# A matrix read in blocks from memory: each block a solid stretch, or each partition's chunks side by side

**Profile.** The page is one execution under the profiler, slowest core; times in us unless marked ns, Lnnn a source line. Parts: engine busy times, 40 slices in busy tenths (PEclk is TensorE's granted clock), DMA queues, the critical chain, the costliest instruction groups (busy, mean ns, idle before and its releaser), DMA issues.

```text
span 74.9 us, 922 instructions
## 1 busy us (share of the span) xinstructions
PE 52.2 (70%) x298; PEld 19.2 (26%) x298; DVE 45.6 (61%) x51; ACT 2.4 (3%) x5; POOL 35.8 (48%) x37
## 2 busy tenths in 40 slices
PE   0000899966939859499395893976939859999930
PEld 0000233602213123032130321302303123547920
DVE  4400882946919559197393882946919559879350
ACT  6000000000000000000000000000000000003020
POOL 6100752916609358094390762916709358891000
PEclk9999999999999999999999999999999999999999
DMA  1999999999999999999999999999999999999502
GB/s 17 363 408 451 413 413 439 456 422 439 431 431 413 431 431 448 422 431 439 431 413 413 422 439 448 422 431 439 431 413 413 418 428 404 411 390 393 183 0 70
DMA packets 3457, 29.05 MB, mean 388 GB/s; under 512 B 384, under 2 KB 896, under 8 KB 1792
## 3 DMA queue, kind: packets, MB, share of 16 engines
q1 hardware_dynamic: 3312, 28.97, 92.4%
q10 hardware_dynamic: 144, 0.07, 0.3%
HBM read 28.90 MB, written 0.13 MB: 388 GB/s over the span
## 4 chain that ended last, share of the span: by engine, by line
DMA 63%; PE 29%; SPq 2%; DVE 1%; issue 1%; DVEq 0%
DMA ring<-packed_dram 63%; PE products L156 25%; PE by_row L164 4%; SPq L129 1%; SPq L131 1%; DVE scale L248 0%; DVE result L257 0%; SPq L135 0%; DVE positive L240 0%; DVE inverse L242 0%; DVEq L247 0%; DVEq L239 0%
## 5 line engine op out<-in xcount | busy, mean ns | idle before, releaser
L156 PE MATMUL products<-ring 128*64 128x512 f32 x168 | 44.9, 620 | 19.5 <-DMA ring<-packed_dram 19.5
L210 DVE TENSOR_TENSOR lane_acc<-ring,lane_acc 128x1024 f32<-128x1024 f32 (+1 forms) x36 | 37.8, 1051 | 23.4 <-DMA ring<-packed_dram 22.6
L277 POOL TENSOR_TENSOR pool_acc<-ring,pool_acc 128x512 f32<-128x512 f32 x24 | 30.6, 1276 | 30.6 <-DMA ring<-packed_dram 29.7
L156 PEld LDWEIGHTS products<-ring 128*64 128x64 f32 x168 | 13.6, 141 | 50.0 <-DMA ring<-packed_dram 28.9
L156 PE MATMUL products<-shrinking 128*64 128x512 f32 x18 | 4.9, 601 | 0.0
L210 DVE TENSOR_TENSOR lane_acc<-shrinking,lane_acc 128x1024 f32<-128x1024 f32 x3 | 3.7, 1229 | 0.7 <-DMA shrinking<-packed_dram 0.4
L277 POOL TENSOR_TENSOR pool_acc<-shrinking,pool_acc 128x512 f32<-128x512 f32 x3 | 3.8, 1270 | 0.5 <-DMA shrinking<-packed_dram 0.3
L164 PE MATMUL by_row<-tail 128*64 128x65 f32 x80 | 3.4, 224 | 0.0
L164 PEld LDWEIGHTS by_row<-tail 128*64 128x64 f32 x80 | 3.1, 138 | 0.3 <-DMA tail<-packed_dram 0.3
L266 ACT COPY turned_in<-products 128x256 f32<-128x256 f32 x2 | 0.6, 376 | 66.5 <-PE products L156 66.5
L156 PEld LDWEIGHTS products<-shrinking 128*64 128x64 f32 x18 | 1.9, 136 | 2.1 <-DMA shrinking<-packed_dram 0.8
(11 more groups left out here) (13 smaller groups left out, 3.0 us busy)
## 6 DMA issues: line engine op xcount, KB each, us to landing
ring<-packed_dram SPq DMA_DIRECT2D x11, 2016.0 KB, 10.6
ring<-packed_dram SPq DMA_DIRECT2D x1, 1440.0 KB, 6.6
shrinking<-packed_dram SPq DMA_DIRECT2D x1, 1152.0 KB, 12.8
tail<-packed_dram SPq DMA_DIRECT2D x4, 288.0 KB, 16.2
shrinking<-packed_dram SPq DMA_DIRECT2D x1, 864.0 KB, 14.6
ring<-packed_dram SPq DMA_DIRECT2D x1, 576.0 KB, 3.6
shrinking<-packed_dram SPq DMA_DIRECT2D x1, 576.0 KB, 15.5
tail<-packed_dram SPq DMA_DIRECT2D x1, 160.0 KB, 16.6
```

The lines of the kernel that those rows point to most:

```text
L156: return nc.tensor.matmul(products[DIM * tile:DIM * (tile + 1), :], chunk[:, 0:DIM], chunk[:, DIM:], start=False, stop=False, skip_group_c ...
L210: nc.vector.tensor_tensor(lane_acc[:, 0:lanes, :], chunks, lane_acc[:, 0:lanes, :], ALU.add).then_inc(vector_added, 1)
L277: nc.gpsimd.tensor_tensor(pool_acc[:, :], chunk, pool_acc[:, :], ALU.add).then_inc(pool_added, 1)
```

**Timings so far.**

| what | value |
| --- | --- |
| median of 3 runs | 76.77 us (76.68 to 76.78) |
| profiled execution, its own time | 76.7 us |
| profiled execution, span | 74.9 us |
| TensorE matmul busy | 52.2 us, 70% of the span |
| VectorE busy | 45.6 us, 61% |
| GpSimd busy | 35.8 us, 48% |
| DMA queue of the loads and of one store | 28.97 MB, 92.4% of 16 engines' span |
| granted TensorE clock | 1.0 throughout |

**Task.**

```python
def _L0_rec_ref(inputs, embeddings):          # inputs (512, 12500), embeddings (12500, 64), float32
    out = jnp.matmul(inputs, embeddings)
    s = jnp.sum(inputs, axis=-1, keepdims=True)
    out = jnp.where(s > 0, out / s, jnp.zeros_like(out))
    return out
```

**Change tried.** The host now lays the packed matrix out as 128 rows, one for each partition, each with that partition's 98 chunks of 576 floats one after another. A load takes the same stretch of columns from all 128 rows. Before, each load read one contiguous block of memory. The buckets that a partition gets differ from before; the sizes and the order of the loads do not.

```diff
-    def rows_of(first, chunks):
-
-        return packed[bass.ds(first, chunks * P), :].rearrange("(p c) f -> p c f", c=chunks)
+    def chunks_from(first, chunks):
+
+        return packed[:, bass.ds(first * WIDTH, chunks * WIDTH)].rearrange("p (c f) -> p c f", f=WIDTH)
...
-                sp.dma_start(ring[:, 0, first:first + n], rows_of(first * P, n)).then_inc(slot_loaded[0], 16)
+                sp.dma_start(ring[:, 0, first:first + n], chunks_from(first, n)).then_inc(slot_loaded[0], 16)
...
-                sp.dma_start(ring[:, s], rows_of(s * CHUNKS * P, CHUNKS)).then_inc(slot_loaded[s], 16)
+                sp.dma_start(ring[:, s], chunks_from(s * CHUNKS, CHUNKS)).then_inc(slot_loaded[s], 16)
...
-                                 rows_of((r * SLOTS + s) * (CHUNKS * P), CHUNKS)).then_inc(slot_loaded[s], 16)
+                                 chunks_from((r * SLOTS + s) * CHUNKS, CHUNKS)).then_inc(slot_loaded[s], 16)
...
-                             rows_of(RING_END + first * P, n)).then_inc(shrinking_loaded[i], 16)
+                             chunks_from(RING_END // P + first, n)).then_inc(shrinking_loaded[i], 16)
...
-                at = SHRINKING_END + c * P
-                sp.dma_start(tail[:, c, 1:], packed[at:at + P, :]).then_inc(tail_loaded[c], 16)
-            at = TAIL_END - P
+                at = (SHRINKING_END // P + c) * WIDTH
+                sp.dma_start(tail[:, c, 1:], packed[:, at:at + WIDTH]).then_inc(tail_loaded[c], 16)
+            end = TAIL_END // P * WIDTH
+            at = end - WIDTH
...
-            sp.dma_start(tail[:, TAIL - 1, 1:1 + cut], packed[at:at + P, 0:cut]).then_inc(last_loaded[0], 16)
-            sp.dma_start(tail[:, TAIL - 1, 1 + cut:], packed[at:at + P, cut:]).then_inc(last_loaded[1], 16)
+            sp.dma_start(tail[:, TAIL - 1, 1:1 + cut], packed[:, at:at + cut]).then_inc(last_loaded[0], 16)
+            sp.dma_start(tail[:, TAIL - 1, 1 + cut:], packed[:, at + cut:end]).then_inc(last_loaded[1], 16)
...
     packed[:BUCKETS, DIM:] = np.asarray(r_inputs).T
+    packed = packed.reshape(P, TAIL_END // P * WIDTH)
```

**Predicted.** The prediction took the kernel to be bound by its loads, with TensorE setting the end only behind the last ring load. It summed 76.77 us + 0 for the new addresses = 76.8 us, range 76.2 to 78.0 us.

**Outcome.** About level: a run takes 0.47% more time than it did.

The changed kernel took 77.16 us (median of 18 runs, 76.90 to 77.43), the kernel before 76.76 us beside it (18 runs, 76.65 to 77.72): a ratio of 1.0047, 95% interval 1.0031 to 1.0062. That is 0.4 us lost, small but clear of the noise. Now and then an execution takes over 1.5% longer than the others of its kernel; the medians and ranges hold such executions, the ratios and their intervals do not. The profiled execution of the changed kernel took 77.28 us with a span of 75.5 us; that of before took 76.7 us with 74.9 us. This pair is 0.58 us apart, more than the medians, so the sizes read from the two traces are somewhat too large for the typical run; their place is what counts.

The account below looks back on a forecast made before the run.

Parts of the forecast that it names:

- What bounds the kernel: Whole kernel: loads bind it, DMA engines 0.99 to 1.02 busy; TensorE sets the end only behind the last ring load, 60.83 us.
- Same packets, same rate in the stream: All loads: runs stay 16,128 bytes per seven chunks, 3457 packets expected; engines already full, at 422 to 435 GB/s.
- the 1792: DMA packets of all loads: of 3457 expected, 1792 were said to be between 2 and 8 KB.
- a pitch of 441 x 512 bytes: Source addresses: partitions' runs 225,792 bytes apart, an odd multiple, so streams should not all meet on one part of memory.
- That takes nothing off the path and adds no instruction: Chain of waits: only source addresses move; matmuls, adds, issues, semaphores, bytes and destinations stay, so no time is saved there.
- I put the likely cost at zero: Loads from the new memory order: likely cost 0 us, added to 76.77 us.
- The way to slower: Ring loads: runs spread over 28.9 MB make every packet a little longer; 3.7 us, time 80.5 us; slower at all had 0.33.
- the 402 GB/s of the late stretch: Rate from 64 to 68 us, taken as the slowed ring rate in place of about 428: 6% of 58.7 us.
- a milder form: Ring loads: the same slowing of every packet, but only 1%, costing 0.6 us.
- a gain of at most 0.5 us: Full stream: better memory order could lift 422 to 432 GB/s to 435, about 1% of 50 us.
- The largest single chance, 0.41: Whole time: chance of staying within 0.2%, beside 0.26 for faster and 0.33 for slower.

**Why the prediction was right and where it was wrong.**

**The main cause.** The change costs 0.4 us, and the profiled pair has it at the start of the run. The first packets of the idle DMA engines take longer when the 128 partitions' runs lie 225,792 bytes apart than when they lie end to end: the first 16 took 733 ns on the mean in place of 436, the first load landed 4.1 us after its issue in place of 3.6, and the chain's first piece grew from 15.28 to 15.85 us, 0.57 us of the 0.58 us by which this pair of executions differs. Over 16 engines the longer packets make only 0.32 us on the mean; the loss is larger because a load is complete with the last of its 16 completion signals, which came 0.60 us later (4.53 us in place of 3.94), and this lag was still there at the last ring load (60.91 in place of 60.31). With the first load alone read from spread addresses and all others solid, the kernel took 76.99 us against 76.76 (ratio 1.0036, 1.0018 to 1.0054), with the first landing at 4.1 us; with the third load alone spread, while the engines were streaming, it took 76.70 against 76.69 (1.0003, 0.9993 to 1.0012). So the price is that of a spread load at the start; for the one load in the stream that was tried it is at most 0.12%, 0.09 us.

**What bounds the kernel: right.** It was said that the loads bound it and that TensorE sets the end only behind the last ring load. The delay of the first load reached the end: TensorE's last stretch began at 61.42 us in place of 60.83 and took 7.46 us, as before.

**Same packets, same rate in the stream: right.** The counts are the same to the packet (the forecast took the 1792 for packets between 2 and 8 KB; it is the number of all packets under 8 KB, and 1792 - 896 = 896 lie between 2 and 8 KB, before and after), and the full ring loads' 16,128-byte packets took 604 ns on the mean in both traces. The forecast argued that a pitch of 441 x 512 bytes would not bring the streams together on one part of the memory. The Trainium skill, "DMA: Bandwidth & Descriptors", section "Latency and other measured facts", reports for copies between two tensors in device memory, 128 rows of 16 KiB each, a rate that falls with the row pitch at large powers of two: 207 GB/s in each direction at 512 KiB, 164 at 2 MiB and 103 at 4 MiB, where a pitch of 4 MiB and 4 KiB gave 214. The trace here has only the other side of it: at 220.5 KiB, not a power of two, 426 to 432 GB/s stayed from 20 to 60 us. No run here used a power of two.

**"That takes nothing off the path and adds no instruction": true, and the step that failed stands next to it.** From it and the pitch the forecast went to "I put the likely cost at zero". It costed the memory order by the running stream alone. The sum needed a term for the first packets, which begin with no other load in flight; it measured 0.4 us. The trace for it was at hand: the kernel before moved only 276 GB/s from 2 to 3 us, so packets were already slow there, and the change altered just what they read.

**The way to slower: right in its direction, wrong in its form.** It was to be every packet taking a little longer, 3.7 us at the 402 GB/s of the late stretch (428 / 402 makes it 6.5% and 3.8 us), 0.6 us in a milder form. The loss is near the milder form's size, but no steady packet was slower; the first ones were. The 402 GB/s were never a sign of it either: that stretch stands at 400 GB/s after the change, with smaller loads in both.

**The figures.** 76.8 us was forecast and 77.16 measured, inside the range of 76.2 to 78.0. The range held the loss without having its mechanism, by a milder form of another one. Its lower end came from a gain of at most 0.5 us if the stretches at 422 to 432 GB/s rose to 435; the four stretches from 20 to 60 us, at 429, 426, 432 and 422, would give 0.7 us. No such gain was measured. The largest single chance, 0.41, stood on no change within 0.2%, and the outcome, 0.47% slower, had 0.33.

**What stays open.** Why the first packets are slow at far-apart addresses isn't shown. A solid first load from a second tensor cost 0.2% too (76.88 against 76.69 us), so the place of the first load matters as well as its spread, and the 0.36% measured with the first load spread, from a second tensor, can't be divided between the two by times: the intervals, 1.0018 to 1.0054 and 1.0011 to 1.0028, overlap. What tells spread from solid is the start of eight profiled executions, one of each kernel: the last completion signal of the first load came at 4.51 to 4.58 us in the three that start spread and at 3.80 to 4.26 us in the five that start solid. Of the later loads only the third was tried spread by itself. Nor was it tried how the cost goes with the pitch or with the number of distinct places.

**What to carry to other kernels.**

Cost a change of the order in memory in two terms: the running stream, by the packet time in the middle of the trace, and the start, by the first landing and the GB/s of the first microseconds. In a kernel bound by its loads, what the slowest part of the first load loses can arrive at the end in full, so look at the last completion signal and not at the mean packet; the same order in a later load can cost next to nothing. Taking only the first load from a solid tensor of its own is no sure repair: the changed kernel so altered was still at a ratio of 1.0027 (1.0011 to 1.0044) to the kernel before, beside 1.0047 (1.0031 to 1.0062), and a solid first load from a second tensor had a price of its own, 1.0020.

**What the runs showed of the hardware that was not expected.**

- A packet of 4608 bytes takes 178 ns in the stream, but the first 16 of a run took 317 to 436 ns from a solid block and 606 to 733 ns from runs 225,792 bytes apart.
- Regions that nothing had read before cost little once packets were in flight: 181 ns against the 178 ns of a second reading of 4608 bytes, 608 against 602 ns for 16,128.
- The 16 completion signals of a load keep their distance: 0.4 us from first to last in the kernel before and 0.8 us in the changed one, at the first load as at the last ring load 56 us later.
- One more 576 KB load ahead of all others, from spread addresses, cost 2.0 us (79.20 us against 77.16), where its bytes at 430 GB/s make 1.4 us; 0.4 us of the rest appeared in the second round of the ring, unexplained.
